# Attention scores as 64-row by 128-column products in two row tiles in place of 64 by 64 in four tiles

**Trace summary.** The page is one execution under the profiler, slowest core; times in us unless marked ns, Lnnn a source line. Parts: engine busy times, 40 slices in busy tenths (PEclk is TensorE's granted clock), DMA queues, the critical chain, the costliest instruction groups (busy, mean ns, idle before and its releaser), DMA issues.

```text
span 227.6 us, 5299 instructions; the slowest of 8 cores (226.4 to 227.6 us)
## 1 busy us (share of the span) xinstructions
PE 220.8 (97%) x2172; PEld 202.0 (89%) x2172; DVE 169.2 (74%) x357; ACT 110.1 (48%) x197; POOL 15.4 (7%) x50
## 2 busy tenths in 40 slices
PE   7899999999999999999999999999999999999992
PEld 7788999898899898998988997999999989999992
DVE  2998999999948999949999379956999923332334
ACT  2578687644524636488486696219642221222100
POOL 3000600000820022000000000000000000000000
PEclk9999999999999999999999999999999999999999
DMA  5999867787738777777767300699300000000003
GB/s 117 253 343 306 263 145 150 146 158 150 147 101 251 210 226 230 222 176 165 167 157 164 72 4 0 169 286 336 138 0 0 0 3 0 0 0 3 0 0 86
DMA packets 13097, 30.40 MB, mean 134 GB/s; under 512 B 1424, under 2 KB 2960, under 8 KB 12816
## 3 DMA queue, kind: packets, MB, share of 16 engines
q1 hardware_dynamic: 12672, 29.68, 50.2%
q10 hardware_dynamic: 400, 0.36, 0.5%
HBM read 29.58 MB, written 11.99 MB: 183 GB/s over the span
## 4 chain that ended last, share of the span: by engine, by line
PE 89%; DVE 7%; DMA 1%; issue 1%; ACT 0%; DVEq 0%; ACTq 0%
PE banks L624 35%; PE banks L840 28%; PE banks L708 9%; PE banks L739 8%; PE banks L906 3%; DMA ctx_in<-in_ctx_dram 1%; PE banks L632 1%; PE banks L726 1%; DVE wkv_lo L1355 1%; DVE x_n L1213 1%; DVE x_stats L1201 1%; PE banks L758 1%; PE banks L749 1%; PE banks L781 0%; DVE stats L1152 0%
## 5 line engine op out<-in xcount | busy, mean ns | idle before, releaser
L1137 ACT ACTIVATE full<-banks,smalls 128x448 f32<-128x448 f32 x16 | 10.0, 635 | 39.3 <-PE banks L840 39.3
L1032 ACT ACTIVATE probs<-banks 128x672 f32<-128x672 f32 x32 | 20.9, 733 | 11.1 <-PE banks L708 11.1
L840 PE MATMUL banks<-b_lo,h 128*128 128x448 f32 x64 | 23.4, 365 | 0.0
L840 PE MATMUL banks<-b_hi,h 128*128 128x448 f32 x64 | 23.4, 365 | 0.0
L840 PE MATMUL banks<-a_hi,ff_early 128*128 128x448 f32 x64 | 23.3, 364 | 0.0
L987 ACT COPY keys<-banks 128x375 f32<-128x375 f32 x32 | 15.1, 474 | 16.9 <-PE banks L624 16.8
L840 PE MATMUL banks<-a_lo,ff_early 128*128 128x448 f32 x64 | 23.2, 362 | 0.0
L1252 DVE RECIPROCAL oT<-banks 128x448 f32<-128x448 f32 (+1 forms) x8 | 22.2, 2772 | 1.3 <-PE banks L726 1.3
L708 PE MATMUL banks<-q_full,keys 64*64 64x112 f32 x768 | 21.9, 260 | 0.3 <-issue 0.3
L708 PEld LDWEIGHTS banks<-q_full,keys 64*64 64x64 f32 x768 | 19.1, 133 | 2.7 <-issue 1.3
L991 ACT COPY v<-banks 128x512 f32<-128x512 f32 x24 | 14.1, 588 | 13.8 <-PE banks L624 13.8
(11 more groups left out here) (176 smaller groups left out, 490.4 us busy)
## 6 DMA issues: line engine op xcount, KB each, us to landing
ff_copy<-in_ff_dram SPq DMA_DIRECT2D x44, 256.0 KB, 5.1
ff_early<-ff_copy SPq DMA_DIRECT2D x12, 512.0 KB, 4.7
h<-ff_copy SPq DMA_DIRECT2D x8, 512.0 KB, 10.4
ctx_in<-in_ctx_dram SPq DMA_DIRECT2D x3, 384.0 KB, 14.5
raw_q<-in_wq_dram SPq DMA_DIRECT2D x4, 256.0 KB, 9.2
raw_o<-in_wo_dram SPq DMA_DIRECT2D x1, 1024.0 KB, 13.8
w<-ff_copy SPq DMA_DIRECT2D x1, 1024.0 KB, 15.4
raw_kv_K<-in_wkv_K_dram SPq DMA_DIRECT2D x3, 256.0 KB, 9.1
```

Source lines behind the costliest of these rows:

```text
L840: made = nc.tensor.matmul(ps[:, cols], w_of(w[:, k, m * P:(m + 1) * P]), x_of(part[i][:, k, cols]), start=first and i == 0, stop=last and ...
L1032: nc.scalar.activation(probs[:, g % PROBS].rearrange("p h c n -> p h (c n)"), banks[0:SP_, first:first + 2, 0:SC * NQ], ACT.Exp).then_inc( ...
L1137: nc.scalar.activation(full[:, m % 2, :], bank((name, m))[:, 0:ROWS], ACT.Gelu, scale=s[:, m:m + 1]).then_inc(act_emptied, 1)
```

**Starting point.**

| | before |
|---|---|
| median of 3 runs (lowest to highest) | 230.05 us (229.97 to 230.29) |
| the profiled execution: its own time, and its span on the slowest core | 229.4 us, 227.6 us |
| TensorE matmuls busy, share of the span | 220.8 us, 97% |
| VectorE, ScalarE busy | 169.2 us (74%), 110.1 us (48%) |
| share of TensorE in the chain that ended last | 89% |
| share of line 708 (scores), of line 739 (values) in that chain | 9%, 8% |
| granted TensorE clock, mean over the span, by core | 0.995 to 1.000 |

**Computes.**

```python
lat = layernorm(layernorm(x)); ctx = layernorm(ctx_1024)
q = (lat @ Wq).reshape(b, n, 16, 64).transpose(0, 2, 1, 3)      # n = 112
k, v = jnp.split(ctx @ Wkv, 2, axis=-1)                         # 375 rows, 16 heads of 64
attn = jnp.einsum('bhnd,bhsd->bhns', q, k) * 64 ** -0.5         # the scores
attn = jax.nn.softmax(jnp.clip(attn, -11.0, 11.0), axis=-1)
x = x + jnp.einsum('bhns,bhsd->bhnd', attn, v).transpose(...).reshape(b, n, 1024) @ Wo + bo
h = silu(lin(layernorm(x), w1)) * lin(layernorm(x), w2)
x = x + lin(gelu(lin(gelu(lin(h, h1)), h2)), w3)
```

**Modification.** The two products over the halves of a chunk become one product over the whole chunk, with 128 columns of keys as the stationary operand; each head is a row tile of 64 rows by 128 columns. The last chunk of a pair raises the semaphore by 2 and not by 4, and the two waits on it follow.

```diff
-                sp.wait_ge(scores_ready, 4 * E * PAIRS)
+                sp.wait_ge(scores_ready, 2 * E * PAIRS)
...
                     for c in range(SC):
-                        for first in (0, HALF):
-                            for h in range(2):
-                                rows = slice(h * D, (h + 1) * D)
-                                last = nc.tensor.matmul(banks[first:first + HALF, slot_bank(g, h), c * NQ:(c + 1) * NQ],
-                                                        keys[rows, m, c * SP_ + first:c * SP_ + first + HALF],
-                                                        q_full[rows, m, e * NQ:(e + 1) * NQ], start=True, stop=True)
-                                if c == SC - 1:
-                                    last.then_inc(scores_ready, 1)
+                        for h in range(2):
+                            rows = slice(h * D, (h + 1) * D)
+                            last = nc.tensor.matmul(banks[:, slot_bank(g, h), c * NQ:(c + 1) * NQ], keys[rows, m, c * SP_:(c + 1) * SP_],
+                                                    q_full[rows, m, e * NQ:(e + 1) * NQ], start=True, stop=True)
+                            if c == SC - 1:
+                                last.then_inc(scores_ready, 1)
...
-                    act.wait_ge(scores_ready, 4 * g + 4)
+                    act.wait_ge(scores_ready, 2 * g + 2)
```

**Effect.** Change in run time: +0.81%.

| | before | after |
|---|---|---|
| median us (lowest to highest), 4 runs each | 230.01 (229.65 to 230.29) | 231.55 (231.42 to 231.73) |
| ratio of after to before, 95% interval | | 1.0081 [1.0069, 1.0093] |
| profiled execution: span of the slowest core, us | 227.6 | 229.6 |
| score stages in the chain of waits, summed, us | 21.68 | 23.40 |
| score records of matmuls | 768 | 384 |

The kernel became slower: by 0.8% or 1.9 us by the ratio, by 1.5 us by the medians of the table. In some executions the cores of one die were granted a lower clock and took longer; medians and ratios leave these out, and where the kernel before had no others, in the last two experiments, stages are read in place of totals. The sum before holds the 0.30 us of "issue" in the middle of its seventh stage. First the chain of waits of the changed kernel, against the earlier trace rows: start us, us, engine and line, records.

A forecast was written before the change was run, and what follows sets the result against it. TensorE, busy for 97% of the span, was taken to bound the kernel through all eight score stages. 230.05 us + 0.8 for wider loads - 0.3 for fewer instructions = 230.6 us, range 229.2 to 233.5 us.

The forecast's parts named there:

- the main term: Score stages: wider weight loads lengthen each of 24 rounds by 4 ns, 0.1 us per stage, +0.8 us over eight.
- 24 rounds before and after, in tiles side by side: Score stage: 96 records in four tiles become 48 in two, 24 rounds either way, so streaming work per tile is unchanged.
- The worst case of the forecast: Score stages: loads of two row tiles can't overlap, rounds of 213 ns, 20 us more, about 250 us; chance one in seven.
- A round takes 107 ns before and 111 ns after: Score stages: undisturbed 2.56 us over 24 rounds gives 107 ns; 128-column loads, as in feed-forward, make it about 111 ns.
- Against it 0.3 us, from late instructions: Score stages of 2.67 and 2.86 us: excess over 2.56 us may be late instructions; half the instructions credits 0.3 us.
- the credit: Score stages: the 0.3 us taken off the forecast for having half the instructions.
- The way to the other side: Score stages: wide loads hide fully, rounds at the value stage's 102.5 ns, about 229.0 us; faster by over 0.2%: chance 0.22.

The follow-up runs named there:

- the last two experiments: Kernel before with 56 of 112 query columns streamed: 229.58 us; kernel before with exponentials from the fifth pair on cut to one chunk of three: die 0 span 228.2 us, before 228.7.

**Why the range held and the step behind it was too small.**

Forecast was 230.6 us with a range of 229.2 to 233.5 us; measured was 231.55 us. The direction and the mechanism held, and the size of the main term did not. A stage is the scores of four pairs of heads, eight to a kernel; a round is one matmul record in each tile, 24 to a stage.

**Main cause.** Of two things that overlap within a tile, streaming 112 query columns and loading the next stationary operand, the longer sets the round. A 128-column load takes longer than the stream, so the changed kernel is load-bound at 112 ns a round; the kernel before was stream-bound at 96 ns. With 96 key columns in the same two tiles a round was back at 96 ns and the kernel at 0.9968 of before [0.9953, 0.9983]; with 112 columns it was 98.5 ns; with 128 columns and half of the stream it was still 112 ns. The Trainium skill says in "TensorE: Matmul & The Clock Gate", section "LDWEIGHTS (loading the stationary operand)", that a load takes about its columns / 1.2 ns whatever its rows are. By that an estimate is 107, 93 and 53 ns for 128, 112 and 64 columns. The trace agrees in slope: the rounds were 112 and 98.5 ns, and 58 ns in the kernel before with half of its stream, about 5 ns above each; and loads of 64 and of 128 rows lasted the same 188 ns.

**"24 rounds before and after, in tiles side by side" held.** One product over the full 128 rows, in place of two row tiles, left a steady stage at 2.86 us (2.87 with the tiles). The worst case of the forecast, loads of the two row tiles that take turns and 20 us more, did not come. The Trainium skill's page "TensorEngine Tiling (Array Packing)", section "Key Properties", says that tiles run their loads and matmuls in parallel, and this stage agrees.

**"A round takes 107 ns before and 111 ns after" is the step that failed.** The 111 ns, read from feed-forward products with the same 128 columns to load and 112 to stream, was right. The 107 ns was the length of a stage divided by its 24 rounds; it held the filling of the tiles and a wait. In mid-stage four records start every 96 ns. So a round grew by 16 ns and not by 4 ns: a mean over a stage was set against a distance between starts. That gives 24 x 16 ns = 0.38 us a stage, and 3.1 us over eight, where the forecast had 0.8 us.

**"Against it 0.3 us, from late instructions" had the sign right, the size wrong and the cause wrong in the main.** The score stages grew by 23.40 - 21.68 = 1.7 us on the slowest cores, not by 3.1 us. Each stage of before held a wait of its fourth pair for the exponential of the first pair, which frees its banks. With the exponentials cut to a third from the fifth pair on, the kernel before had stages of 2.46 us where it had 2.56 and 2.67 us, with just as many instructions. Its first stage, which that run could not show, has the same late fourth pair as the second. Against 8 x 2.46 us = 19.7 us the eight stages of before held 2.0 us more. The changed kernel has 8 x 2.87 us and 0.44 us more in the seventh: its slower pairs give ScalarE the time that TensorE used to wait for. So each stage grew by 2.87 - 2.46 = 0.41 us, 3.3 us in all, and 1.6 us of that took the place of delays that were there before. Of these, some 1.1 us were the waits for exponentials and 0.2 us a wait in the seventh stage, whose cause stays open. The last 0.3 us is the one long stage of 2.86 us (2.56 us on another core). Its delay lies inside the fourth pair, where records start up to 164 ns apart and the code waits for nothing. Late instructions are not excluded there: no stage of the changed kernel shows such a delay on any core, but neither does the kernel with short exponentials and as many instructions, from its second stage on.

**Luck in the number.** The main term was 2.3 us too small and the credit 1.3 us too small. These two errors cancelled in part, which left the sum 1.0 us short and the result well inside the range.

**The way to the other side**, wide loads that hide fully, has no support: the stream of 112 fp32 columns, 96 ns, is too short to cover a load of 128, 112 ns. The value stage, on which that way rested, has two tiles of 64 stationary columns, so its rounds told nothing of a wide load.

**What to carry to other kernels.**

For each tile, set the time of its load against that of its stream: in these fp32 products the round was the longer of the two, 96 ns for 112 streamed columns, and 96, 98.5 and 112 ns with 96, 112 and 128 stationary columns. Doubling the width of a tile is free only up to the width of the stream. Halving the number of products did not shorten a round. Read a step as the distance between starts in mid-stage, never as the length of a stage divided by its count, before comparing two kernels. If a stage holds waits for its consumer, price them apart, since slower work can run under them.

**What the runs showed of the hardware.**

- Four tiles of 64 by 64 took four matmul records in 58 ns once the stream was halved, 15 ns each, with a load for each. Nothing in the issue of instructions held them at more than that.
- Going from row tiles to the full array costs time: the projections behind a score stage took 11.32 us behind two row tiles, 11.30 us behind four tiles, and 11.14 us when the scores used the full array too. The Trainium skill's page "TensorEngine Tiling (Array Packing)", section "Key Properties", says that a change of tiling mode drains TensorE; these 0.18 us agree with it.
